# SyncE's wait for all stores, moved behind the block's common close of the engines

**Trace summary.** How to read it: one execution, slowest core, us unless ns; L and a number is a source line. 1 busy time by engine, 2 the same in 40 slices (tenths; PEclk the granted TensorE clock), 3 DMA queues, 4 the chain that set the end, 5 groups by cost and what they waited for, 6 DMA issues and landing times.

```text
span 72.5 us, 1211 instructions
## 1 busy us (share of the span) xinstructions
PE 69.1 (95%) x412; PEld 62.5 (86%) x412; DVE 44.8 (62%) x126; ACT 33.6 (46%) x89; POOL 10.6 (15%) x27
## 2 busy tenths in 40 slices
PE   5999999999999999999999999999999999999950
PEld 5589999999999999999868888888888888998840
DVE  2175998097910998894088995897793256303560
ACT  5322452668747610728991089649918950000000
POOL 2200000000399200006000060033008000000000
PEclk9999999999999999999999999999999999999999
DMA  0798999999500000000000000000000022720374
GB/s 3 230 294 236 359 338 368 381 350 312 193 6 0 0 0 0 0 14 0 0 5 0 0 0 0 0 0 0 0 0 0 9 111 92 270 106 0 146 270 163
DMA packets 6533, 7.71 MB, mean 106 GB/s; under 512 B 768, under 2 KB 4864, under 8 KB 6528
## 3 DMA queue, kind: packets, MB, share of 16 engines
q1 hardware_dynamic: 6528, 7.65, 31.8%
HBM read 5.55 MB, written 2.10 MB: 105 GB/s over the span
## 4 chain that ended last, share of the span: by engine, by line
PE 95%; DVE 1%; issue 0%
PE bank L392 67%; PE bank L407 21%; PE bank L495 3%; PE bank L414 2%; PE bank L402 2%; DVE xT_sb L758 1%
## 5 line engine op out<-in xcount | busy, mean ns | idle before, releaser
L392 PE MATMUL bank<-F_hi,xT_hi 128*128 128x274 f32 (+2 forms) x68 | 22.6, 332 | 0.0
L392 PE MATMUL bank<-F_lo,xT_hi 128*128 128x274 f32 (+2 forms) x68 | 22.4, 330 | 0.0
L392 PE MATMUL bank<-F_hi,xT_lo 128*128 128x274 f32 (+2 forms) x68 | 22.4, 329 | 0.0
L392 PEld LDWEIGHTS bank<-F_hi,xT_lo 128*128 128x128 f32 x68 | 12.8, 188 | 1.1
L392 PEld LDWEIGHTS bank<-F_hi,xT_hi 128*128 128x128 f32 x68 | 12.8, 188 | 1.0
L392 PEld LDWEIGHTS bank<-F_lo,xT_hi 128*128 128x128 f32 x68 | 12.8, 188 | 1.0
L732 DVE TENSOR_TENSOR xT_sb<-bank,b_sb 128x512 f32<-128x512 f32 x7 | 4.7, 689 | 8.0 <-PE bank L392 8.0
L407 PE MATMUL bank<-M2T_hi,W_lo 128*128 128x240 f32 (+1 forms) x32 | 9.3, 317 | 0.0
L288 ACT COPY hgT<-W_sb 32x128 f32<-32x128 f32 x24 | 7.1, 297 | 4.5 <-DVE W_sb L671 4.0
L288 ACT COPY M2T_sb<-W_sb 32x128 f32<-32x128 f32 x24 | 7.1, 297 | 3.8 <-DVE W_sb L671 3.2
L407 PE MATMUL bank<-M2T_lo,W_hi 128*128 128x240 f32 (+1 forms) x32 | 8.8, 320 | 0.0
(11 more groups left out here) (89 smaller groups left out, 93.4 us busy)
## 6 DMA issues: line engine op xcount, KB each, us to landing
xT_sb<-in_xT_dram SPq DMA_DIRECT2D x4, 512.0 KB, 7.8
out_dram<-xT_sb SPq DMA_DIRECT2D x7, 256.0 KB, 2.0
M2T_sb<-in_M2T_dram SPq DMA_DIRECT2D x4, 205.0 KB, 4.3
W_sb<-in_W_dram SPq DMA_DIRECT2D x3, 256.0 KB, 4.4
M2T_sb<-in_M2T_dram SPq DMA_DIRECT2D x4, 120.0 KB, 4.0
M1T_sb<-in_M1T_dram SPq DMA_DIRECT2D x1, 272.0 KB, 6.5
W_sb<-in_W_dram SPq DMA_DIRECT2D x2, 128.0 KB, 2.3
B_sb<-in_B_dram SPq DMA_DIRECT2D x1, 256.0 KB, 8.8
```

The source lines that it names most:

```text
L392: mm = nc.tensor.matmul(dst, lhsT, rhs, start=first and n == 0, stop=last and n == len(terms) - 1)
```

**Timings so far.**

| what | before |
|---|---|
| median of 3 runs | 74.52 us (74.11 to 74.58) |
| time of the profiled execution | 74.3 us |
| its span in the trace | 72.5 us |
| TensorE busy | 69.1 us, 95% of the span |
| VectorE, ScalarE, GpSimd busy | 44.8, 33.6, 10.6 us |
| last arithmetic (VectorE, line 758) | starts at 69.96 us, 0.42 us long |
| stores, issue to landing | 1.7 to 2.1 us each, median 2.0 |
| granted TensorE clock | 1.0 of full speed |

**Computes.**

```python
base   = einsum('btd,od->bto', x, W)
logits = einsum('btd,ed->bte', x, Wr) + 5.0 * one_hot(language)   # top 2, softmax -> gates
y      = base + 2.0 * lora(x, gates, A, B)                         # E = 8 experts, R = 16
base2  = einsum('bsd,od->bso', y, W_base) + b_base
g      = softmax(y @ W_gate.T) - sigmoid(y @ W_thr.T + b_thr) / 8  # negative ones cut to 0, normalised
out    = x + base2 + 2.0 * einsum('ner,ne,eor->no', h2, g, B2)
```

**Change tried.** The block gets an exit stack of its own, which is closed by hand after the last engine's program, and SyncE's wait comes behind it.

```diff
-        block = ctx.enter_context(nc.Block())
+        engines = ctx.enter_context(ExitStack())
+        block = engines.enter_context(nc.Block())
...
                 sp.dma_start(out_tiles[T - 1, :, half], out_sb[:, T - 1, half]).then_inc(stored, 16)
-
-            sp.wait_ge(stored, 16 * (T + 1))
...
+        engines.close()
+
+
+        nc.sync.wait_ge(stored, 16 * (T + 1))
+
```

**Effect.** New time over old: 0.9883, so faster.

| what | before | after |
|---|---|---|
| median | 74.5 us (74.11 to 74.77, 6 runs) | 73.69 us (73.2 to 73.89, 6 runs) |
| ratio to before | | 0.9883, 95% interval 0.985 to 0.9916 |
| profiled execution: time, span | 74.3, 72.5 us | 73.38, 72.1 us |
| time around the span (time less span) | 1.8 us | 1.3 us |

The kernel became about 1.2% faster, 0.0117 x 74.5 = 0.87 us. The profiled execution shows where to look: its span is shorter by 0.4 us, but its time by 0.9 us. The other 0.5 us lie around the span, where the trace has no rows. In all six runs after the change, time less span is 1.28 to 1.34 us.

The account below looks back on a forecast made before the run. The prediction took TensorE to bound the kernel up to the last output tile, with the change touching only what follows. Hiding the 0.4 us close gave 74.52 - 0.4 = 74.1 us, range 73.5 to 74.55.

Parts of the forecast that it names:

- the work up to the last store isn't touched, and the landing stays: Up to the last landing: the stores, their issue (1.06 us) and their 1.4 us of landing stay unchanged.
- the close moves ahead of the landing and is hidden by the wait: Kernel's end: SyncE enters the close at about 70.75 us, is through at about 71.15, and its wait ends at 72.1.
- this is worth 0.4 us: After the last landing: the close costs 72.5 - 72.1 = 0.4 us, to be hidden behind the wait.
- the likeliest time is the old median less 0.4 us: Whole kernel: 74.52 - 0.4 = 74.1 us, 0.5% less.
- a larger gain that could be: Around the span (1.8 us): other engines, released about 1 us earlier, save some tenths more, down to about 73.6 us.
- the strongest way to the other side: In the close: SyncE's drain waits for stores in flight, so the close still follows the landing; about 74.6 us.
- faster by over 1%: Whole kernel: outcome of a time more than 1% below before, given a chance of 0.2.
- within 1%: Whole kernel: outcome of a time within 1% of before, given a chance of 0.74.

**Why the prediction was right in its path and short by the time around the span.**

The main cause first. The change gains in two places, and the one that measured larger has no row in the trace. About 0.35 us is the block's close (the engines' drains and their barrier), which no longer follows the landing of the last store. About 0.5 us is the end of the execution behind the last recorded instruction: before, all five engines came out of the close together, and the time around the span (device time less the span of the recorded instructions) was 1.8 us; with SyncE alone behind the stores it is 1.3 us. Holding all five engines until the landing brought it back to 1.82 us at a ratio of 0.9956 to before (0.9926 to 0.9986), and holding GpSimd alone did so too (1.82 us). With GpSimd alone let go early and the other four held it was 1.59 us, as with TensorE held alone (1.60). So the 0.5 us is the difference between GpSimd's ending (1.82 us around the span) and SyncE's (1.30), done while the last store is in flight: about 0.2 us of it by letting GpSimd go early, the rest by letting TensorE, ScalarE and VectorE go too.

Point by point:

- That the work up to the last store isn't touched, and the landing stays: right. From the start of the last two issues to the last landing it is 2.43 us before and 2.44 us after, and the stores ran at 262 GB/s in the last stretch of both.
- That the close moves ahead of the landing and is hidden by the wait: right. SyncE was forecast to be through at about 71.15 us and was at 71.0, with the last output 0.08 us sooner; its wait for the stores fell from 1.4 to 1.0 us and ended at 72.1, where it was forecast.
- That this is worth 0.4 us: right within 0.05 us. From the last landing to the end of the span it was 0.39 us before (72.125 to 72.514 us) and is 0.03 us after (72.051 to 72.085 us), so about 0.35 us went. Holding all five engines behind the hidden close, which leaves this term alone, measured 0.33 us by the ratio, with an interval of 0.10 to 0.55. That the two profiled spans differ by the forecast 0.4 us is in part chance: 0.08 of it is an earlier last output.
- That the likeliest time is the old median less 0.4 us: this is the step that failed. It takes the 1.8 us around the span as unchanged, and they fell to 1.3. The prediction named this mechanism, other engines doing their part of the ending while SyncE waits, but only as a larger gain that could be, with "some tenths", and left it out of the sum. It measured 0.5 us, more than the term in the sum. With both terms the sum is 74.5 - 0.35 - 0.5 = 73.65 us, beside the measured 73.69. The range, 73.5 to 74.55 us, held the result because its lower end was set for this possibility.
- That the strongest way to the other side was SyncE's drain waiting for stores in flight: it did not happen. The drain took 122 ns with the last store in flight, 7 ns when all had landed; the store needed about 1.4 us from the end of its issue. SyncE's drain does not wait for the landing here.
- That faster by over 1% had a chance of 0.2, and within 1% 0.74: the less likely of the two came, at 1.17%, though the interval (0.84 to 1.5%) reaches below 1%. What could have raised it was in view: time and span differed by 1.8 us, all five engines reached that stretch together, and afterwards four of them would reach it 1.1 us before the fifth. What could not be read from one trace is which of the engines needs how much of the 1.8 us.

The Trainium skill, in "Runtime: NRT & Kernel Launch", section "The ~15µs preamble/postamble breakdown", lists behind the kernel a barrier that waits for all engines (about 1.5 us), a reset of semaphores on each engine (about 1.5 us) and a further barrier with a reset of the DMA rings (about 2 us). The runs agree that an ending follows the kernel's last instruction: the time around the span depends on which engine comes last, 1.30 us with SyncE and 1.82 us with GpSimd. In size they differ: all that the device time holds around the span here is 1.3 to 1.8 us, with whatever lies ahead of the first recorded instruction in it, so the stages of that table can't be told apart in these numbers, and the measured ones decide.

What stays open: what GpSimd does for 0.5 us longer than SyncE, which no row shows, and whether the engines end independently or hand the end on from one to the next in a fixed order. Both make the same numbers when one engine or a group comes last, and no run here parts them.

**What to carry to other kernels.**

As far as this one kernel shows, whatever must be waited for last should be waited for by one engine, behind the common close, so that the other engines' closing, and the close itself, run while the last transfer is in flight; here that is 0.8 to 0.9 us of a kernel of 74.5 us. Choose for it the engine with the shortest ending. Here SyncE left 1.30 us around the span, VectorE 1.40, ScalarE 1.46, TensorE 1.60, GpSimd 1.82. And compare time with span in each run before the last instruction of the trace is taken for the end of the path: a gain or a loss behind it has no row.

**What the runs showed of the hardware.**

- The end of an execution is not the same for all engines: with one engine held back by about 1.1 us, the time around the span was between 1.30 us (SyncE) and 1.82 us (GpSimd), and for the two groups tried it was that of the longest member (four engines without GpSimd 1.59 us, all five 1.82 us). Behind the same close, with the same single wait as last instruction, the engines differ by up to 0.5 us.
- SyncE's drain took 122 ns with a store in flight, and 7 ns with none; neither is near the 1.4 us until the landing.
